# A router in one pass over the nodes, with place tables from one-hot products and results added into the output by accumulating scatters

## What was changed

One pass over the groups now does the linear step, the transposes of its result and the logits of the rows before normalization; mean and deviation are applied to the logits afterwards, with the column sums of the router's weights. ScalarE normalizes the rows, which go to DRAM in node order; the linear step's result goes straight to the output. One-hot matrices of a slot's place and unit are multiplied on TensorE into two tables, the node and the weight of each slot. The tiles gather their rows by the first table, ScalarE scales the results by the second, and scatters that accumulate add them into the output. The first tile's rows and weights are requested in `route`.

```diff
+            sp.wait_ge(S["set2"], CONSTS)
+            sp.dma_start(scratch["x3"][N:N + 128, :], zero_rows[:, :]).then_inc(S["out_set"], 16)
+            sp.dma_start(out[N:N + 128, :], zero_rows[:, :]).then_inc(S["out_set"], 16)
+            for t in range(G):
+                sp.wait_ge(S["x2_ready"], 2 * t + 2)
+                for p, rows in token_rows(out, t):
+                    sp.dma_start(rows, keep["x"][p, t, :]).then_inc(S["out_set"], 16)
+            for t in range(G):
+                sp.wait_ge(S["x3_ready"], t + 1)
+                for p, rows in token_rows(scratch["x3"], t):
+                    sp.dma_start(rows, keep["acc"][p, t, :]).then_inc(S["out_set"], 16)
+            sp.wait_ge(S["planned"], 1)
+            e = sp.value_load(plan["tile_expert"][0:1, ORDER[0]:ORDER[0] + 1], min_val=0, max_val=NEXP - 1)
+            for f in range(FF // 128):
+                sp.dma_start(plan["raw"][f][:, :], a["wc"][bass.ds(e, 1), f:f + 1].rearrange("e f p w -> p (e f w)")
+                             ).then_inc(plan["raw_in"][f], 16)
...
+            pool.wait_ge(S["out_set"], 16 * (2 + 4 * G))
+            pool.wait_ge(S["tokens_ready"], 1)
+            for j in range(2):
+                pool.indirect_dma_start(
+                    out=plan["xs"][:, j, :], out_offset=None, in_=scratch["x3"],
+                    in_offset=bass.IndirectOffsetOnAxis(ap=plan["token"][:, j:j + 1], axis=0)).then_inc(plan["xs_in"], 16)
...
+            for t in range(G):
+                x_t = keep["x"][:, t, :]
                 dve.wait_ge(S["o_ps"], t + 1)
...
+                dve.tensor_tensor(x_t[:, MUL:D].rearrange("p (u m) -> p m u", m=3), ps_o[t % 2][:, 1:4, :],
+                                  x_t[:, MUL:D].rearrange("p (u m) -> p m u", m=3), ALU.add).then_inc(S["x2_ready"], 1)
+                dve.tensor_tensor(x_t[:, 0:MUL], ps_o[t % 2][:, 0, :], x_t[:, 0:MUL], ALU.add).then_inc(S["x2_ready"], 1)
+                if t > 0:
+                    statistics(t - 1)
...
+            link(dve.tensor_tensor(offset[:, :, :], mv[:, :, 0:1].to_broadcast([NG, G, NEXP]),
+                                   router[:, 0:1, :].to_broadcast([NG, G, NEXP]), ALU.mult))
+            dve.wait_ge(S["l_ps"], G)
+            dve.tensor_tensor(logit[:, :, :], ps_l[:, :, :], offset[:, :, :], ALU.subtract)
...
+            dve.scalar_tensor_tensor(shift[:, :], mv[:, :, 0], -1.0, rstd[:, :], ALU.mult, ALU.mult).then_inc(S["norm2_ready"], 1)
+            link(dve.tensor_tensor(logit[:, :, :], logit[:, :, :], rstd[:, :].unsqueeze(2).to_broadcast([NG, G, NEXP]), ALU.mult))
+            link(dve.tensor_tensor(logit[:, :, :], logit[:, :, :], router[:, 1:2, :].to_broadcast([NG, G, NEXP]), ALU.add))
...
+            link(dve.tensor_tensor(pos_i[:, :], rank[:, 0, :], rank[:, 1, :], ALU.add))
+            dve.tensor_scalar(part_i[:, 0, :], pos_i[:, :], 127, None, ALU.bitwise_and)
+            link(dve.tensor_scalar(part_i[:, 1, :], pos_i[:, :], 7, None, ALU.logical_shift_right))
+            link(dve.tensor_copy(part[:, :, :], part_i[:, :, :]))
+            def slots(first):
+                return dve.tensor_tensor(in_slot[:, first:first + G, :],
+                                         iota_slot[:, :].unsqueeze(1).to_broadcast([NG, G, 128]),
+                                         part[:, 0, first:first + G].unsqueeze(2).to_broadcast([NG, G, 128]), ALU.is_equal)
+            def spread(values):
+                return values.rearrange("p i g -> p (i g)").unsqueeze(2).to_broadcast([NG, 2 * G, UNITS])
+            link(dve.tensor_tensor(in_unit[:, :, :], iota_unit[:, :].unsqueeze(1).to_broadcast([NG, 2 * G, UNITS]),
+                                   part[:, 1, :].unsqueeze(2).to_broadcast([NG, 2 * G, UNITS]), ALU.is_equal))
+            dve.tensor_tensor(entry[:, :, 0, :], in_unit[:, :, :], spread(number[:, :, :]), ALU.mult)
+            dve.tensor_tensor(entry[:, :, 1, :], in_unit[:, :, :], spread(weight[:, :, :]), ALU.mult).then_inc(S["entries_ready"], 1)
+            slots(0).then_inc(S["slots_hot"], 1)
+            slots(G).then_inc(S["slots_hot"], 1)
...
+            dve.tensor_copy(plan["tile_expert"][:, :], by_pair[:, :]).then_inc(S["planned"], 1)
+            dve.wait_ge(S["table_ps"], 1)
+            link(dve.tensor_scalar(none[:, :], ps_table[:, 0, :], 0.0, spare[:, :], ALU.is_equal, ALU.mult))
+            dve.scalar_tensor_tensor(plan["token"][:, :], ps_table[:, 0, :], -1.0, none[:, :], ALU.add, ALU.add
+                                     ).then_inc(S["tokens_ready"], 1)
+            link(dve.tensor_copy(plan["weight"][:, :], ps_table[:, 1, :]))
...
+            def normed(t):
+                act.activation(keep["acc"][:, t, :], keep["x"][:, t, :], ACT.Identity, scale=rstd[:, t:t + 1],
+                               bias=shift[:, t:t + 1]).then_inc(S["x3_ready"], 1)
...
+            def linear(t):
                 pe.wait_ge(S["accT_ready"], t + 1)
                 wait(pe, S["x2_ready"], 2 * t - 2)
...
                 for m in range(3):
...
+                    pe.matmul(ps_o[t % 2][:, 1 + m, :], accT[t % 2][:, 1 + m, :], wo1[:, :], start=True, stop=True)
+                pe.matmul(ps_o[t % 2][:, 0, :], accT[t % 2][:, 0, :], wo0[:, :], start=True, stop=False)
+                pe.matmul(ps_o[t % 2][:, 0, :], ones[0:1, :], bo0[:, :], start=False, stop=True).then_inc(S["o_ps"], 1)
...
+            def logits(t):
+                pe.wait_ge(S["x2T_ready"], t + 1)
+                for c in range(4):
+                    ins = pe.matmul(ps_l[:, t, :], x2T[t % 2][:, c, :], rw[:, c, :], start=(c == 0), stop=(c == 3))
+                ins.then_inc(S["l_ps"], 1)
...
+            pe.wait_ge(S["set2"], CONSTS)
+            for c in range(4):
+                pe.matmul(ps_c[0:NG, 0, :], ones[:, :], rw[:, c, :], start=(c == 0), stop=(c == 3))
+            pe.matmul(ps_c[0:NG, 1, :], ones[0:1, :], rb[:, :], start=True, stop=True).then_inc(S["router_ps"], 1)
+            for t in range(G + 2):
+                if t < G:
+                    linear(t)
+                if t + 2 < G:
+                    turn_acc(t + 2)
+                if 1 <= t < G + 1:
+                    turn_x2(t - 1)
+                if t >= 2:
+                    logits(t - 2)
...
+            pe.wait_ge(S["entries_ready"], 1)
+            pe.wait_ge(S["accT_ready"], G)
+            for c in range(2 * G):
+                if c % G == 0:
+                    pe.wait_ge(S["slots_hot"], c // G + 1)
+                ins = pe.matmul(ps_table.rearrange("p i u -> p (i u)"), in_slot[:, c, :],
+                                entry[:, c, :, :].rearrange("p i u -> p (i u)"), start=(c == 0), stop=(c == 2 * G - 1))
+            ins.then_inc(S["table_ps"], 1)
...
-                sp.dma_start(xs[:, 0:SIZE[s], :], rows_of(scratch["x_slots"], s)).then_inc(S["xs_in"], 16)
...
+            def gather(s):
+                if has(s):
+                    pool.wait_ge(S["xT_ps"], UNIT[s])
+                    for j in range(SIZE[s]):
+                        pool.indirect_dma_start(
+                            out=xs[:, j, :], out_offset=None, in_=scratch["x3"],
+                            in_offset=bass.IndirectOffsetOnAxis(ap=plan["token"][:, places(s, j)], axis=0)).then_inc(xs_in, 16)
+            def scatter(s):
+                for j in range(SIZE[s]):
+                    pool.wait_ge(S["y_ready"], UNIT[s] + j + 1)
+                    wait(pool, added, 16 * (UNIT[s] + j))
                     pool.indirect_dma_start(
...
+                        out=out, out_offset=bass.IndirectOffsetOnAxis(ap=plan["token"][:, places(s, j)], axis=0),
+                        in_=y[:, j, :], in_offset=None, compute_op=ALU.add).then_inc(added, 16)
+            gather(1)
+            for s in range(TILES):
+                gather(s + 2)
+                scatter(s)
+            pool.wait_ge(added, 16 * UNITS)
...
+                wait(act, added, 16 * UNIT[s])
                 for j in range(SIZE[s]):
                     if LARGE[s]:
                         act.wait_ge(S["y_ps"], 2 * LARGES[s] + j + 1)
                     else:
                         act.wait_ge(S["chunk_done"], LITTLE[s + 1] * FC)
...
+                    act.activation(y[:, j, :], ps_y[j][:, :], ACT.Copy, scale=plan["weight"][:, places(s, j)]
+                                   ).then_inc(S["y_ready"], 1)
-                act.activation(y[:, j, :], ps_y[j][:, :], ACT.Copy).then_inc(S["y_ready"], 1)
-                act.wait_ge(S["y_ready"], UNIT[s + 1])
-                act.dma_start(rows_of(scratch["y_slots"], s), y[:, 0:SIZE[s], :]).then_inc(y_out, 16)
```

More of the change, by code:

```diff
@@ L946, in sb, with route @@
             return ctx.enter_context(nc.sbuf_tensor(name, shape, dt))
[L947 to L950, removed]
+        fc = FF // 128
+        plan = {"weight": sb("weight", [128, UNITS]),
+                "token": sb("token", [128, UNITS], I32),
+                "tile_expert": sb("tile_expert", [1, TILES], I32),
```

(194 more changed lines are left out.)

61 lines of the change are left out of this document (21 added, 40 removed).

## What the kernel has to compute

```python
def _L0_ffn_ref(x, router_w, router_b, fc1_w, fc1_b, fc2_w, fc2_b):
    logits = jnp.einsum('btd,ed->bte', x, router_w) + router_b
    topk_val, topk_idx = jax.lax.top_k(logits, 2)
    weights = jax.nn.softmax(topk_val, axis=-1)
    cw = jnp.einsum('btk,btke->bte', weights, jax.nn.one_hot(topk_idx, 8))
    h = jnp.einsum('btd,efd->btef', x, fc1_w) + fc1_b
    h1, h2 = jnp.split(h, 2, axis=-1)
    y = jnp.einsum('bteh,edh->bted', jax.nn.silu(h1) * h2, fc2_w) + fc2_b
    return jnp.einsum('bted,bte->btd', y, cw)
...
out = irrep_linear(segment_sum(edge_feat, edge_dst) + self_x, W_o0, b_o0, W_o1) + old_x
x = x + out
x = x + _L0_ffn_ref(_layernorm(x)[None], ...)[0]
```

## Baseline

| what | value |
| --- | --- |
| time, median of 3 runs | 2123.22 us (2121.28 to 2124.3) |
| the profiled execution: time | 2122.78 us |
| the profiled execution: span of the trace | 2121.1 us |
| TensorE (PE) busy | 1903.0 us, 90% |
| VectorE (DVE) busy | 1646.5 us, 78% |
| ScalarE (ACT) busy | 1489.4 us, 70% |
| GpSimd (POOL) busy | 1052.7 us, 50% |
| indirect DMA issues of POOL | 332 + 332 for the edges, 20 + 20 for slots |

### One profiled run, no edit

How to read it: one execution, slowest core, us unless ns; L and a number is a source line. 1 busy time by engine, 2 the same in 40 slices (tenths; PEclk the granted TensorE clock), 3 DMA queues, 4 the chain that set the end, 5 groups by cost and what they waited for, 6 DMA issues and landing times. The chain is left out here.

```text
span 2121.1 us, 40882 instructions
## 1 busy us (share of the span) xinstructions
PE 1903.0 (90%) x11045; PEld 1429.4 (67%) x11045; DVE 1646.5 (78%) x3950; ACT 1489.4 (70%) x4149; POOL 1052.7 (50%) x1076
## 2 busy tenths in 40 slices
PE   1777799999999999999999999979269999999990
PEld 1555566666666666666666666648268888988880
DVE  8964599999999999999999999974244445444532
ACT  2986699999999999999999999951044445444530
POOL 0000788888888888888888888730400000000004
PEclk9888799999999999999999999985579999999995
DMA  2011545545454545454555455412365677666744
GB/s 74 15 33 42 168 149 156 152 154 157 150 159 149 160 148 161 149 160 150 157 153 155 154 154 156 150 61 103 78 249 209 243 258 249 207 241 249 252 156 150
DMA packets 126007, 332.43 MB, mean 157 GB/s; under 512 B 23084, under 2 KB 72553, under 8 KB 125785
## 3 DMA queue, kind: packets, MB, share of 16 engines
q0 software_dynamic: 46144, 169.09, 25.7%
q1 hardware_dynamic: 73111, 152.49, 21.2%
q10 hardware_dynamic: 6530, 8.25, 1.1%
HBM read 282.16 MB, written 26.32 MB: 145 GB/s over the span
## 5 line engine op out<-in xcount | busy, mean ns | idle before, releaser
L625 POOL DMA_INDIRECT rec<-in_rec,ids x332 | 346.0, 1042 | 101.1 <-DVE feat L745 94.5
L636 POOL DMA_INDIRECT rows<-node_rows,rec x332 | 321.9, 970 | 78.1 <-issue 77.5
L916 PE MATMUL ps_sum<-feat,oh 128*125 128x512 f32 x664 | 342.3, 597 | 6.1 <-DVE w L737 6.1
L645 POOL TENSOR_TENSOR v<-rows,w 128x384 f32<-128x384 f32 x332 | 328.2, 1016 | 30.9 <-DVE w L681 28.2
L805 ACT ACTIVATE term<-rows,rec 128x128 f32<-128x128 f32 x996 | 323.7, 392 | 0.0
L1360 POOL DMA_INDIRECT acc<-y_slots,slot x20 | 24.9, 1246 | 542.8 <-ACTq L1275 537.0
L745 DVE SCALAR_TENSOR_TENSOR feat<-feat,rec,v 128x128 f32<-128x128 f32 x996 | 286.9, 339 | 0.1
L1517 PE MATMUL ps_h<-xT,w 128*128 128x256 f32 x1920 | 252.1, 288 | 4.2 <-DVE w L1446 4.2
L1517 PEld LDWEIGHTS ps_h<-xT,w 128*128 128x128 f32 x1920 | 241.3, 192 | 17.9 <-issue 13.4
L904 PE MATMUL ps_f<-w,z 64*128 64x512 f32 x664 | 241.7, 443 | 2.2 <-issue 1.9
L907 PE MATMUL ps_s<-w,z 64*128 64x512 f32 x664 | 241.7, 443 | 0.0
(11 more groups left out here) (259 smaller groups left out, 4375.1 us busy)
## 6 DMA issues: line engine op xcount, KB each, us to landing
raw<-in_wc SPq DMA_DIRECT2D x136, 769.0 KB, 4.5
q0s<-tab SPq DMA_DIRECT2D x166, 125.0 KB
x_slots<-zero_slots SPq DMA_DIRECT2D x9, 768.0 KB, 8.9
rec<-in_rec,ids POOLq DMA_INDIRECT x332, 3.5
rows<-node_rows,rec POOLq DMA_INDIRECT x332, 4.5
xs_tile<-x_slots SPq DMA_DIRECT2D x10, 512.0 KB
y_slots<-y ACTq DMA_DIRECT2D x10, 512.0 KB, 2.7
x<-in_x SPq DMA_DIRECT2D x1, 2500.0 KB
```

What stands on the lines that cost most here:

```text
L625: pool.indirect_dma_start(out=rec[s % R][:, t, 0:REC], out_offset=None, in_=a["rec"], in_offset=bass.IndirectOffsetOnAxis(ap=keep["ids"][: ...
L636: pool.indirect_dma_start(out=rows[k][:, t, :], out_offset=None, in_=scratch["rows"], in_offset=bass.IndirectOffsetOnAxis(ap=rec[s % R][:, ...
L645: pool.tensor_tensor(v3[:, t, :, :], rows[k][:, t, 4 * MUL:ROW].rearrange("p (m u) -> p m u", m=3), w[:, t, MUL:2 * MUL].unsqueeze(1).to_b ...
L916: pe.matmul(ps_sum[:, :], oh[c][:, t, :], feat[:, t, 0:4 * MUL], start=(t == 0), stop=False)
```

## A guess before measuring

Three stretches were taken to set the end: the router passes, moving rows into slots, and collecting results; the expert tiles, about 520 us, stay. Gains of 6 + 18 + 37 = 61 us gave 2062 us, range 2038 to 2080.

## On the chip

Faster: a run takes 3.0% less time than it did.

The changed kernel takes 2059.59 us (median, 2058.47 to 2061.91), the kernel before 2122.78 us in the same comparison: a ratio of 0.970 (95% interval 0.9688 to 0.9712), 63 us less. The prediction was 2062 us.

What follows compares the result with a forecast made beforehand.

Steps and rivals of the forecast that it cites:

- The tail: After the last expert result: one accumulating scatter, 9 to 10 us with the end, replaces 47 us of gathers and stores; 37 us gained.
- The scatters hide in the expert stage: In the expert tiles, about 520 us and bound by TensorE: the stage should hide its gathers and scatters.
- The feared case: Expert tiles: slow accumulating scatters stall TensorE some 4 us in each of 17 tiles, about 2130 us; chance of slower 0.03.
- Rows into tiles: From slots ready to first rows turned: one-hot products, two gathers and landing, about 24 us instead of 42.5; 18 us gained.
- The prediction's terms for the two gathers: Between slots and first rows turned: two gathers of 1.25 us, and some 7 us of landing beside the early weight loads.
- The pass: Router: no bias products (4 us) or wait between passes (some 4 us), column sums cost some 2 us; logits about 6 us earlier.
- The clock stays at 0.50: Router pass: TensorE's granted clock stays at 0.50, as through both passes before; a rise would give about 2035 us.

## Looking back

### Why the prediction was right, and what it missed

The time fell by 63 us because three waits with little work in them were taken off the path: 37 us behind the last tile, where twenty gathers collected the results, 18 us ahead of the first one, where twenty scatters carried rows into slots, and 8 us at the router. Putting them back one at a time cost 36.2 us (results collected at the end: 2095.77 us), 16.5 us (rows scattered into slots and the first tile's weights requested as late as before: 2076.05 us) and 8.4 us (two passes over the node groups: 2067.97 us), together 61 us.

- **The tail, forecast 37 us.** Right in size and in mechanism. After the last result twenty gathers of 1.2 us, sums and stores ran for 47.4 us; now one scatter runs, which adds the result into the output, and the end comes 9.9 us after the result.
- **The scatters hide in the expert stage.** Right. From the first rows turned to the last result it took 522.7 us before and 523.2 us after, and 522.9 us in the kernel that collects the results at the end again. The feared case, TensorE stalling because accumulating scatters are slow, does not occur: in the trace TensorE waits for nothing that a scatter frees.
- **Rows into tiles, forecast 18 us.** The traces show 18.4 us from the slots to the first rows turned (42.5 to 24.1). The prediction's terms for the two gathers, 2.5 us of issue and 7 us of landing beside the early weight loads, came to 9.5 us; from the first gather's issue to the barrier between routing and experts it took 9.1 us. What it had too small is the price of requesting the weights early: it counted 1.1 us, 7 against 5.9 us of landing, and that 5.9 us is a median over scatters, loads and zero stores of the slots together; the scatters alone landed in 5.5 us. In the kernel that requests the weights after the barrier the gathers took 5.4 us to the barrier, 3.7 us less. In that stretch of the changed kernel the weight loads keep the DMA engines at a share of 1.0 (420 GB/s). The Trainium skill, "DMA: Bandwidth & Descriptors", section "Queues, rings and completion order", says that each engine takes turns between its queues by packets; the trace agrees in so far as the gathers land during the weights' transfer, only later. The request did not pay: without it the first product came 2.1 us sooner after the slots (27.9 against 30.0 us), and two executions took 2054.06 and 2054.62 us, about 5 us less than the changed kernel. Their pass ran at half clock by their time; no trace of them was kept, so the way from 2 to 5 us is open. With scatters instead of gathers the early request cost 7.9 us (2083.99 against 2076.05 us). So the gathers by themselves are worth about 22 us (2076.05 against some 2054 us, the weights late in both), and the early request takes about 5 of them back.
- **The pass, forecast 6 us.** Mis-sized: putting the two passes back cost 8.4 us, and the traces show 7.8 us up to the logits, 9.4 us from the start of routing. A group takes 5.96 us of TensorE against 3.55 and 3.02 us in the two passes, 0.6 us less and not 0.4, and between the passes TensorE stood idle for 5.15 us, not 4, as the second pass of the kernel before shows at its first transposes:

```profile
1467.94 1.90 PE L1237 MATMUL ps_T<-ident,x3s 125*128 125x125 f32 x8 [5.15 <-DVE x3s L1109]
```

- **The clock stays at 0.50.** That came out, but the reason given, that it had done so through both passes, does not carry, and that the forecast of 2062 us stood on it was in part luck. The number is the granted TensorE clock as a share of full speed: 0.50 is 1.2 GHz, 1.00 is 2.4 GHz. The same instructions ran at 1.00 from the third group on in the trace of the kernel that requests the first tile's weights after the barrier (2034.38 us, logits 22 us earlier), and from the first in the kernel with six products of 125x500 columns put ahead of the pass: 2035.49 us, all five executions between 2034.71 and 2039.13. A group then takes 3.16 us. So the half clock is no property of this stream. The trace with the products shows the clock at 1.00 from 1426 us on, before them, and through the pass. Without them it was at 1.00 too when routing began and fell to 0.50 before the pass: from 1.00 (1425 to 1426 us) to 0.55 (1426 to 1430) in the changed kernel, and in the kernel with the late weights only from 1431.5 on, to rise again ten us later. So with the products the clock held; that they would raise it from half is not shown, nor whether it is their width that does it or that they fill the 1.2 us in which TensorE waits for parameters there. The Trainium skill, "TensorE: Matmul & The Clock Gate", Part 1, says that "the default state is throttled, and activity releases the throttle". By that rule, read from busy time, the changed kernel's pass, busy for 48.00 of 48 us, would have risen to 2.4 GHz and the kernel taken about 2035 us, an estimate from the time with the products; the trace shows 1.2 GHz to its end, so busy time in the rows does not tell.

Open: why two of four executions of the kernel with late weights rose by themselves, and none of the four of the changed kernel; by their times, nor did any of the twelve of the three kernels that share its pass (results collected at the end, rows scattered with early and with late weights). In the trace that rose, the clock was at full speed through the first transposes (eight in 1.04 us, 1.90 us in the changed kernel's), and it still fell before it rose again.

### What to carry to other kernels

Look for stretches in which one queue issues small transfers one after the other while TensorE waits, and move the transfers into the stage that TensorE bounds: 37 of the 63 us came from there, and the stage grew by 0.6 us at most. A transfer requested early is not free: when it fills the DMA engines just as a small one on the path is due, the small one lands later (here 7.1 us for a gather beside the weights, 3.5 us without). Where a stretch is busy on TensorE and the granted clock stands at half, try a few products ahead of it: here 5.2 us of them saved 24 us.

### What was not expected of the hardware

The accumulating scatters took 1.6 us to issue in the median where plain ones took 1.2 us, and landed in 5.7 us in the median (4.6 to 11.4), where the plain scatters of rows in the kernel before took 5.5 us (4.4 to 6.6) and its plain gathers of results 6.1 us (3.9 to 8.6): in landing, adding in DRAM showed no price that stands out, in issue 0.4 us. TensorE ran for 58 us without a gap at the half clock (1431.83 to 1489.8) and ran the same instructions at the full clock in other executions.
